# Graph layer on one core: two of eighty gathered tiles copied by columns out of SBUF, window sums one chunk earlier, tail in the middle

## Chip, cores and metric

One core of a Trainium2 chip runs one launch. The metric is the device time of a launch in microseconds. All data are float32.

## What is computed

`h = relu(layernorm(x))` for 12500 nodes of 64 features. Then one message for each of 212500 edges, which are sorted by `dst`, a mean over the messages of a node, and a projection:

```
msg = relu(concat(h[src], edge_x) @ W_pre + b_pre)      # 128 -> 128
z   = segment_sum(msg, dst) / max(deg, 1)
out = x + where(deg > 0, relu(z @ W_up + b_up) + h, h)  # 128 -> 64
```

## The kernel before, in words

**Tiles and chunks.** A tile is 128 edges, a chunk is four tiles (J = 4), there are 415 chunks and a tail of 20 edges. Fifteen chunks come first (FIRST), the other 400 in 20 bodies of 20 chunks. Body 0 stands alone; VectorE, TensorE and ScalarE or SyncE then run bodies 1 to 19 in loops with a register as index. VectorE and TensorE have two such loops, of bodies 1 to 9 and 10 to 19, and between them they count misplaced edges. `comb` is a ring of ten chunk buffers: half of each row is `h[src]`, the other half the edge's own features.

**Gathers.** `h` is computed in `nodes` (SBUF, node p*97+k on partition p, the last 84 nodes in an extra column block) and stored to `h_table` in DRAM. POOL gathers a tile with one indirect DMA (L462), when TensorE has turned the chunk that used the buffer nine chunks earlier (L482). In bodies 1 to 19 three tiles of the eighty (chunks 3, 10 and 17, the fourth tile of each) are not gathered by POOL but fetched row by row with plain DMAs, 52 rows by SyncE's queue and 76 by ScalarE's (`fetch_rows`, L271 to L275). Each row's address is a register, loaded 28 or fewer at a time (L266) from a table that SyncE brings into SBUF.

**A chunk.** TensorE turns four tiles into PSUM (`turn`, L625), VectorE copies them to SBUF (`evacuate`, L876), TensorE multiplies them with `w_pre` (`multiply`, L631), VectorE takes the maximum with -b_pre (`message`, L882; the bias comes back at the projection), and TensorE multiplies the messages with a one-hot of `dst` less the chunk's base node (`sum_window`, L641; one-hot made at L869). VectorE adds the window of 64 nodes to the accumulator `acc` in SBUF (`add_window`, L892, L895, L897) at a column offset loaded into a register (L886). The order is written out by hand. In the step of chunk n TensorE does turn(n), multiply(n-1), sum(n-2); VectorE does one_hot(n), evacuate(n), message(n-1), add_window(n-2). Every two groups of five chunks 300 finished nodes are staged (L918), projected (L649, L650), finished (L903 to L922) and stored.

**Queues.** Every engine runs its own instructions in order, and so does each sequencer: loading registers, address arithmetic, waits and DMA issues all stand in the engine's one stream. SyncE's queue loads the edge features of each chunk (L289), the indices, the row offsets (L375), its share of the rows and the parts for the finish. In the profile an engine's name with a q (DVEq) marks what its sequencer does alone.

**The end.** The tail's 20 edges are gathered, turned, multiplied and added after the loops (L702 to L714, L995 to L1004), ScalarE stages the last 500 nodes (L555), and two projections of 250 nodes follow.

Of the kernel before, what the change touches and what calls it, by code (L numbers as in the profile page):

```python
# [5 lines left out]
def gnn_kernel(nc, x, src, dst, edge, W_pre, b_pre, W_up, b_up, out):  # L6
# [3 lines left out]
    N, D = x.shape  # L10
# [27 lines left out]
    MIDDLE = BODIES // 2  # L38
    PAIRS = RAW // 2
# [28 lines left out]

    NK = N // P
# [13 lines left out]
    EXTRA = (N - LOOP_FIN * FIN) // (2 * NP)  # L83
    G_FIN = N // (2 * NP)
    assert LOOP_FIN * FIN + EXTRA * 2 * NP == N and G_FIN * 2 * NP == N and LOOP_FIN == SB // 2 * BODIES and FS * FP == FIN
# [22 lines left out]
    edge_chunks = edge[0:TAIL0, :].rearrange("(c p j) f -> c p j f", p=P, j=J)  # L108
    row_chunks = src[FIRST * CHUNK:TAIL0].rearrange("(i c e) -> i c e", i=BODIES, c=SC)[:, ROW_U[0]::ROW_U[1] - ROW_U[0], :]
# [4 lines left out]
    row_table = nc.dram_tensor("row_table", [BODIES, ROW_TILES * P], i32)  # L114
    h_bytes = h_table[:, :].rearrange("n f -> (n f)").bitcast(mybir.dt.uint8)
    h_main = h_table[0:MAIN, :].rearrange("(p k) f -> p k f", k=NK)

    with ExitStack() as ctx:
# [3 lines left out]
        def sem(name):  # L122
# [14 lines left out]

        nodes = sb("nodes", [P, NK + 1, D])
        stats = sb("stats", [P, NK + 1, 6])
# [25 lines left out]
        row_src = sb("row_src", [BODIES, ROW_TILES, CHUNK], i32)  # L165
        row_off = sb("row_off", [BODIES, ROW_TILES, P], i32)
        row_at = [sb(f"row_at{r}", [1, P], i32) for r in range(ROW_TILES)]
        onehot = [sb(f"onehot{k}", [P, J, WIN]) for k in range(U)]
# [10 lines left out]
        tail_onehot = sb("tail_onehot", [TAIL, WIN])  # L179

# [6 lines left out]
        more_sums = [sums, sb("more_sums", [P, 2, FIN])]  # L187
        x_part, h_part, res = ([sb(f"{name}{k}", [NP, FS * D]) for k in range(2)] for name in ("x_part", "h_part", "res"))
        xh, upd = sb("xh", [NP, FS * D]), sb("upd", [NP, FS * D])
        assert EXTRA == 2  # L190
        more_x, more_h, more_xh, more_res = (
            [sb(f"more_{name}{e}", [NP, 2, D]) for e in range(EXTRA)] for name in ("x", "h", "xh", "res"))
# [12 lines left out]
        more_ps = [bank[6], bank[0]]  # L205
# [25 lines left out]
        idx_loads_begun, gathers_begun = sem("idx_loads_begun"), sem("gathers_begun")  # L231
        turned, evacuated, multiplied = sem("turned"), sem("evacuated"), sem("multiplied")
        msg_ready, onehot_ready, summed, added = sem("msg_ready"), sem("onehot_ready"), sem("summed"), sem("added")
        deg_summed, deg_added = sem("deg_summed"), sem("deg_added")
        tail_h_in = sem("tail_h_in")
# [14 lines left out]
        DONE = CHUNKS + 1  # L250
# [10 lines left out]

        def after_loop(e):
            return LOOP_FIN * FIN + e * 2 * NP
# [16 lines left out]
        def _(sp):  # L280
# [34 lines left out]
            sp.dma_start(row_src[:, :, :], row_chunks).then_inc(row_src_in, 16)  # L315
# [28 lines left out]
            sp.wait_ge(row_off_made, 1)  # L344
# [17 lines left out]
            def load_more():  # L362
                sp.wait_ge(h_stored, 16 * (len(PIECES) + 1))
                for e in range(EXTRA):
                    sp.dma_start(more_x[e][:, :, :], nodes_of(x, after_loop(e), NP)).then_inc(more_in, 16)
                    sp.dma_start(more_h[e][:, :, :], nodes_of(h_table, after_loop(e), NP)).then_inc(more_in, 16)

            def load_rows_at(i, r):
# [6 lines left out]
                sp.dma_start(row_at[r][:, :], row_table[bass.ds(i, 1), r * P:(r + 1) * P]).then_inc(row_at_in[r], 16)  # L375

# [14 lines left out]
            def load_body(i):  # L391
                first = isinstance(i, int) and i == 0
                for t in range(SB):
                    if t % 2 == 0:
                        load_next_idx(SB // 2 * i + t // 2, t // 2)
                    for u in range(t * U, (t + 1) * U):
# [5 lines left out]
                        rows_part(i, u)  # L402
                    if t == 0 and first:
# [9 lines left out]
            load_body(0)  # L413
            sp.wait_ge(row_table_stored, 16)
            load_body(1)
# [7 lines left out]
            for e in range(EXTRA):  # L423
                sp.wait_ge(more_ready, e + 1)
                sp.dma_start(nodes_of(out, after_loop(e), NP), more_res[e][:, :, :]).then_inc(more_stored, 16)
# [4 lines left out]
            sp.wait_ge(more_stored, 16 * EXTRA)  # L430
# [17 lines left out]
        def _(pool):  # L448
# [24 lines left out]
            for n in range(RAW, FIRST):  # L473
                pool.wait_ge(turned, n - (RING - 1))
                gather(n % RING, h_table, first_idx[:, n // U, n % U, :])
            def gather_body(i, with_rows):
# [35 lines left out]
        def _(act):  # L512
# [76 lines left out]
            for e in range(EXTRA):  # L589
                stage(after_loop(e), more_sums[e])  # L590
# [480 lines left out]
```

## Time and profile before

| | us |
|---|---|
| three runs | 2035.95, 2037.03, 2037.93 |
| median | 2037.03 |
| the profiled execution | 2036.56 |
| its span, first to last instruction | 2034.8 |
| POOL busy | 1523.9 |
| TensorE matmuls busy | 1365.5 |
| VectorE busy | 1209.5 |
| ScalarE busy (its queue's DMA issues not counted) | 57.7 |

A busy time counts what an engine computes; register loads, address operations, waits and DMA issues are not in it. "Idle before" is the time the engine had nothing to do before an instruction, with what ended it; "issue" means that nothing the profile shows was waited for.

### The profile page before, as it was taken

To read this page: it belongs to the slowest core of one execution; us is meant where nothing else is said; L and a number is where in the kernel's file an instruction comes from. 1 tells how busy PE (TensorE), PEld (TensorE's weight loads), DVE (VectorE), ACT (ScalarE), POOL (GpSimd) and SP (SyncE) were. 2 spreads that over 40 slices of the span, in tenths; PEclk is the share of its full clock that TensorE was granted. 3 is DMA by queue.
4 is the path that set the end of the run, shared out by engine and by line. 5 is a ranking of instruction groups with operands and counts; after the bars stand their busy time and mean duration, and the time that the engine had idled before them with its cause. 6 is when DMAs were issued, how large, how long until landed. Compare 5 with 4: busy or idle time off the path is not lost.

```text
span 2034.8 us, 46744 instructions
## 1 busy us (share of the span) xinstructions
PE 1365.5 (67%) x8994; PEld 1318.9 (65%) x8994; DVE 1209.5 (59%) x2992; ACT 57.7 (3%) x107; POOL 1523.9 (75%) x1612
## 2 busy tenths in 40 slices
PE   1876666766676676766657576767767766766676
PEld 0866666666676676666656576667766766666665
DVE  7855555555556565655666565555555656565565
ACT  6500000000000000000000000000000000000000
POOL 7777777777777777777777777777777777777775
PEclk9878888777868777778878877787787778787778
DMA  6422232323222222223223322232323222222321
GB/s 182 96 57 59 59 63 59 62 57 66 62 61 60 61 60 61 59 61 60 60 58 63 62 62 62 59 62 59 67 59 62 60 61 60 62 62 60 62 56 28
DMA packets 381003, 129.78 MB, mean 64 GB/s; under 512 B 353526, under 2 KB 353869, under 8 KB 380601
## 3 DMA queue, kind: packets, MB, share of 16 engines
q1 hardware_dynamic: 320692, 73.29, 17.2%
q0 software_dynamic: 51328, 52.63, 12.2%
q14 instruction: 305, 2.50, 0.4%
q10 hardware_dynamic: 8664, 1.13, 0.3%
q8 instruction: 14, 0.23, 0.1%
HBM read 120.45 MB, written 6.43 MB: 62 GB/s over the span
## 4 chain that ended last, share of the span: by engine, by line
POOL 65%; issue 22%; DMA 6%; PE 4%; DVE 2%; POOLq 1%; ACT 1%; DVEq 0%; SPq 0%; ACTq 0%
POOL comb L462 65%; DMA comb<-h_table,src_idx 6%; PE bank L625 2%; PE bank L631 1%; ACT nodes L527 1%; PE bank L641 1%; DVE stats L760 1%; POOLq L482 1%; POOLq L460 0%; PE bank L649 0%; PE bank L650 0%; DMA nodes<-in_x_dram 0%; DVE nodes L770 0%; DVE e_stats L760 0%; DVE acc L822 0%
## 5 line engine op out<-in xcount | busy, mean ns | idle before, releaser
L462 POOL DMA_INDIRECT comb<-h_table,src_idx x1543 | 1462.8, 948 | 470.9 <-issue 459.0
L625 PE MATMUL bank<-ident,comb 128*128 128x128 f32 x1660 | 335.2, 337 | 609.4 <-DMA comb<-h_table,src_idx 587.6
L625 PEld LDWEIGHTS bank<-ident,comb 128*128 128x128 f32 x1660 | 226.4, 173 | 651.5 <-issue 419.2
L631 PE MATMUL bank<-w_pre,comb_t 128*128 128x128 f32 x3320 | 601.8, 342 | 29.8 <-ACT comb_t L550 26.9
L631 PEld LDWEIGHTS bank<-w_pre,comb_t 128*128 128x128 f32 x3320 | 561.4, 255 | 32.7 <-issue 24.6
L876 DVE COPY comb_t<-bank 128x512 f32<-128x512 f32 x400 | 275.6, 689 | 460.3 <-PE bank L625 455.4
L641 PEld LDWEIGHTS bank<-onehot,msg 128*128 128x128 f32 x3320 | 534.6, 244 | 1.9 <-DVE msg L882 1.8
L641 PE MATMUL bank<-onehot,msg 128*128 128x64 f32 x3320 | 532.5, 317 | 1.4 <-DVE msg L882 1.4
L882 DVE TENSOR_TENSOR msg<-bank,b_neg 128x512 f32<-128x512 f32 x415 | 286.0, 689 | 199.3 <-PE bank L631 194.9
L892 DVE TENSOR_REDUCE deg_win<-onehot 128x64 f32<-128x256 f32 x415 | 244.0, 588 | 51.8 <-issue 12.1
L869 DVE TENSOR_TENSOR onehot<-bank,rel_cols 128x256 f32<-128x256 f32 x415 | 172.9, 417 | 52.5 <-issue 52.5
L895 DVE TENSOR_TENSOR acc<-acc,bank 128x64 f32 x415 | 88.7, 214 | 28.7 <-PE bank L641 26.2
L897 DVE TENSOR_TENSOR acc<-acc,deg_win 128x64 f32 x415 | 94.7, 228 | 4.4
L584 ACT ACTIVATE comb_t<-bank 128x20 f32<-128x20 f32 x1 | 0.2, 188 | 1927.3 <-PE bank L705 1927.3
L649 PE MATMUL bank<-w_up,sums 128*75 128x65 f32 x324 | 52.6, 258 | 2.7 <-ACT sums L555 2.7
L650 PE MATMUL bank<-b_last,sums 128*75 128x65 f32 x324 | 52.0, 256 | 0.0
L462 POOL DMA_INDIRECT comb<-in_x_dram,first_idx x40 | 39.9, 997 | 13.9 <-issue 11.9
L649 PEld LDWEIGHTS bank<-w_up,sums 128*75 128x75 f32 x324 | 41.7, 174 | 2.8 <-issue 2.8
L650 PEld LDWEIGHTS bank<-b_last,sums 128*75 128x75 f32 x324 | 41.4, 173 | 0.0
L462 POOL DMA_INDIRECT comb<-h_table,first_idx x20 | 19.3, 964 | 7.6 <-issue 5.8
L527 ACT ACTIVATE nodes<-nodes,shift,rstd 128x64 f32<-128x64 f32 x68 | 23.0, 425 | 3.3 <-DVE shift L790 3.3
L517 ACT ACTIVATE acc<-zeros 128x2257 f32<-128x2257 f32 (+4 forms) x10 | 22.9, 2304 | 0.0
(101 smaller groups left out, 174.2 us busy)
## 6 DMA issues: line engine op xcount, KB each, us to landing
comb<-h_table ACTq DMA_DIRECT2D x4332, 0.2 KB
comb<-in_edge_attr_dram SPq DMA_DIRECT2D x415, 128.0 KB
comb<-h_table SPq DMA_DIRECT2D x2964, 0.2 KB
comb<-h_table,src_idx POOLq DMA_INDIRECT x1543
x_part<-in_x_dram SPq DMA_DIRECT2D x40, 75.0 KB
h_part<-h_table SPq DMA_DIRECT2D x40, 75.0 KB
out_dram<-res SPq DMA_DIRECT2D x40, 75.0 KB
nodes<-in_x_dram SPq DMA_DIRECT2D x3, 768.0 KB, 10.2
```

The costliest lines, as they stand in the source:

```text
L462: pool.indirect_dma_start(out=comb[k][:, j, 0:D], out_offset=None, in_=table[:, :], in_offset=bass.IndirectOffsetOnAxis(ap=index[:, j:j + ...
L625: last = pe.transpose(ps_t[k % 2][:, j * P:(j + 1) * P], comb[k][:, j, :], ident[:, :])
L631: last = pe.matmul(ps_m[k % 2][:, j * F:(j + 1) * F], comb_t[k % 2][:, j, :], w_pre[:, :], start=True, stop=True)
L641: last = pe.matmul(ps_w[k % 2][:, 0:WIN], msg[k % 2][:, j, :], onehot[k % U][:, j, :], start=(j == 0), stop=(j == J - 1))
L649: pe.matmul(o, own[:, 0, q, :], w_up[:, :], start=True, stop=False)
L650: last = pe.matmul(o, own[:, 1, q, :], b_last[:, :], start=False, stop=True)
L869: dve.tensor_tensor(onehot[k % U][:, :, :], ps_iota.unsqueeze(1).broadcast_to([P, J, WIN]), rel.unsqueeze(2).broadcast_to([P, J, WIN]), AL ...
L876: dve.tensor_copy(comb_t[k % 2][:, :, :], ps_t[k % 2][:, :].rearrange("p (j e) -> p j e", j=J)).then_inc(evacuated, 1)
L882: dve.tensor_tensor(msg[k % 2][:, :, :], ps_m[k % 2][:, :].rearrange("p (j f) -> p j f", j=J), b_neg[:, :].unsqueeze(1).broadcast_to([P, J ...
L892: dve.tensor_reduce(deg_win[:, :], onehot[k % U][:, :, :].rearrange("p j w -> p w j"), AX.X, ALU.add).then_inc(deg_summed, 1)
L895: dve.tensor_tensor(z, z, ps_w[k % 2][:, 0:WIN], ALU.add).then_inc(added, 1)
L897: dve.tensor_tensor(deg, deg, deg_win[:, :], ALU.add).then_inc(deg_added, 1)
```

## The change

In bodies 1 to 19 two more tiles (the fourth of chunks 11 and 18) are no longer gathered by POOL. For these, `nodes` is turned in SBUF: during body 0 TensorE transposes it in 49 blocks of 128 columns (two nodes' features one above the other) and ScalarE copies the result back in 13 pieces. After that one node's `h` is half of one column of `nodes`. VectorE works out for every source of these tiles the column and the half (`columns_of_sources`, once), and SyncE stores both as small tables and loads a body's share before it is used. In each looped body VectorE loads the 256 column numbers into registers, eight at a time, and copies 256 single columns, 16 in each of the chunks 0 to 15. One instruction then zeroes the half that isn't meant (`choose_half`), and TensorE multiplies the tile from there: its edge half with the lower half of `w_pre` (64 rows), and the chosen columns with `w_twice`, the upper half of `w_pre` twice.

The step of chunk n becomes turn(n), sum(n-1), multiply(n) on TensorE and one_hot(n), evacuate(n), add_window(n-1), message(n) on VectorE; the finish stands ahead of the evacuation, the staging too. The tail's edges are computed between the two loops, with buffers of their own, their gather by POOL ahead of body 0. At the end 400 nodes are projected before the last chunk's sum and 100 after it, straight from `acc`.

```diff
+    COL_U = (11, 18)
+    COL_AT = (range(0, 8), range(8, 16))
+    COL_AHEAD = (1, 8)
+    COL_TILES, COL_LOAD = len(COL_U), 8
+    COL_PART = P // len(COL_AT[0])
...
+                        if u in COL_AHEAD and not first:
+                            load_cols_at(i, COL_AHEAD.index(u))
...
                         gather((U + u) % RING, h_table, src_idx[k][:, u % (2 * U), :],
-                               ROW_J if with_rows and u in ROW_U else J)
+                               ROW_J if with_rows and u in ROW_U + COL_U else J)
...
+            for t in range(TURNS):
+                act.wait_ge(nodes_turned, t + 1)
+                first, past = 4 * t * P, min(4 * (t + 1), PAIRS_OF_ROWS) * P
+                act.activation(node_cols[:, first:past], ps_n[:, 0:past - first], ACT.Copy).then_inc(nodes_swapped, 1)
...
+            def multiply_cols(n, k, c, uses):
+
+                pe.wait_ge(evacuated, n + 1)
+                for j in range(J - 1):
+                    pe.matmul(ps_m[k % 2][:, j * F:(j + 1) * F], comb_t[k % 2][:, j, :], w_pre[:, :], start=True, stop=True)
+                o = ps_m[k % 2][:, ROW_J * F:J * F]
+                pe.matmul(o, comb_t[k % 2][D:F, ROW_J, :], w_pre[D:F, :], start=True, stop=False)
+                pe.wait_ge(col_h_made[c], uses)
+                pe.matmul(o, col_h[c][:, :], w_twice[:, :], start=False, stop=True).then_inc(multiplied, 1)
...
                         turn(n, k % RING, uses)
-                    multiply(n - 1, k - 1)
-                    sum_window(n - 2, k - 2)
-                    if u % (2 * U) == U + 3:
+                    sum_window(n - 1, k - 1)
+                    if u in COL_U and not first:
+                        multiply_cols(n, k, COL_U.index(u), i)
+                    else:
+                        multiply(n, k)
...
+            def load_places(i, u, part):
+
+                for c, at in enumerate(COL_AT):
+                    if u in at:
+                        if u == at[0] and part == 0:
+                            dve.wait_ge(col_at_in[c], 32 * i)
+                            dve.sem_inc(cols_begun, 1)
+                        first = COL_PART * (u - at[0]) + COL_LOAD * part
+                        places = nc.values_load_multi_w_load_instructions(
+                            col_at[c][0:1, first:first + COL_LOAD], engines=[mybir.EngineType.DVE], min_val=0,
+                            max_val=PAIRS_OF_ROWS * P - 1, skip_runtime_bounds_check_because="the sources are nodes")[1]
+                        return [(c, e, place) for e, place in zip(range(first, first + COL_LOAD), places)]
+                return []
+
+            def copy_columns(columns):
+                for c, e, place in columns:
+                    copied = dve.tensor_copy(col[c][:, e:e + 1], node_cols[:, bass.ds(place, 1)])
+                    if e == P - 1:
+                        copied.then_inc(cols_copied[c], 1)
+
+            def choose_half(i, c):
+                dve.wait_ge(cols_copied[c], i)
+                dve.scalar_tensor_tensor(out=col_h[c][:, :], in0=col_half[c][:, :], scalar=own_half[:, 0:1], in1=col[c][:, :],
+                                         op0=ALU.is_equal, op1=ALU.mult).then_inc(col_h_made[c], 1)
...
             def body(i):
+                with_cols = not isinstance(i, int)
                 for u in range(SC):
                     n, k = SC * i + (FIRST + u), FIRST + u
                     one_hot(n, k)
+                    if with_cols and u in COL_U:
+                        choose_half(i, COL_U.index(u))
+                    if u % (2 * U) == U + 3:
+                        finish(2 * i + u // (2 * U), u // (2 * U), i + 1)
+                    if u % (2 * U) == U + 1:
+                        stage(2 * i + u // (2 * U), n - 1)
                     evacuate(n, k)
-                    if u % (2 * U) == U + 2:
-                        stage(2 * i + u // (2 * U), n - 2)
-                    message(n - 1, k - 1)
-                    add_window(n - 2, k - 2)
-                    if u % (2 * U) == U + 4:
-                        finish(2 * i + u // (2 * U), u // (2 * U), i + 1)
+                    columns = load_places(i, u, 0) if with_cols else []
+                    add_window(n - 1, k - 1)
+                    message(n, k)
+                    for part in range(1, COL_PART // COL_LOAD if with_cols else 0):
+                        columns += load_places(i, u, part)
+                    copy_columns(columns)
...
+            dve.tensor_copy(tail_comb_t[:, :], ps_tail_t).then_inc(tail_evacuated, 1)
+            dve.wait_ge(tail_multiplied, 1)
+            dve.tensor_tensor(tail_msg[:, :], ps_tail_m, b_neg[0:TAIL, :], ALU.max).then_inc(tail_msg_ready, 1)
```

## Rows read from the trace of the kernel before

**Rows 1.** The page: busy us, share and instructions of each engine.

```profile
PE 1365.5 (67%) x8994; PEld 1318.9 (65%) x8994; DVE 1209.5 (59%) x2992; ACT 57.7 (3%) x107; POOL 1523.9 (75%) x1612
```

**Rows 2.** The page: shares of the chain that ended last, by engine.

```profile
POOL 65%; issue 22%; DMA 6%; PE 4%; DVE 2%; POOLq 1%; ACT 1%; DVEq 0%; SPq 0%; ACTq 0%
```

**Rows 3.** The page: costliest groups; busy us, mean ns, idle before and its releaser.

```profile
L462 POOL DMA_INDIRECT comb<-h_table,src_idx x1543 | 1462.8, 948 | 470.9 <-issue 459.0
```

**Rows 4.** Waits: who waited for whom, us in total, times, longest; SyncE's queue last.

```profile
PE bank L625 <- DMA comb<-h_table,src_idx: 587.6, 309, 4.4
...
DVE comb_t L876 <- PE bank L625: 455.4, 279, 3.8
...
DVE msg L882 <- PE bank L631: 194.9, 303, 6.7
DVE onehot L869 <- issue: 52.5, 27, 3.4
...
SPq L289 <- PE bank L625: 184.1, 120, 7.6
```

**Rows 5.** Lines of ScalarE's queue: count, ns min/median/max, first and last start us.

```profile
L266 ACTq TENSOR_LOAD <-row_at x171: 1528/1909/2234, 154.9 to 1994.3; - x171
...
L592 ACTq TENSOR_LOAD <-n_outside x1: 468/468/468, 2026.7 to 2026.7; - x1
```

**Rows 6.** Timeline of ScalarE's queue from 1000 us: start us, us, what.

```profile
1000.64 9.36 ACTq L274 DMA_DIRECT2D comb<-h_table  x28
```

**Rows 7.** Lines of VectorE and its sequencer (DVEq): ns min/median/max, first and last start.

```profile
L886 DVEq FUSED_REGOPS  x453: 53/190/206, 58.9 to 2024.3; - x151
L886 DVEq TENSOR_LOAD <-base_ok x415: 299/305/548, 58.3 to 2023.9; - x139
...
L897 DVEq FUSED_REGOPS  x415: 57/57/77, 60.2 to 2025.3; - x139
```

**Rows 8.** Timeline of VectorE from 1018.5 us.

```profile
1018.54 0.69 DVE L882 TENSOR_TENSOR msg<-bank,b_neg 128x512 f32<-128x512 f32 x1 [1.02 <-PE bank L631]
1019.37 0.59 DVE L892 TENSOR_REDUCE deg_win<-onehot 128x64 f32<-128x256 f32 x1
...
1020.09 0.23 DVE L897 TENSOR_TENSOR acc<-acc,deg_win 128x64 f32 x1
1020.24 0.42 DVE L869 TENSOR_TENSOR onehot<-bank,rel_cols 128x256 f32<-128x256 f32 x1
1020.57 0.68 DVE L876 COPY comb_t<-bank 128x512 f32<-128x512 f32 x1
```

**Rows 9.** Timeline of VectorE between the two loops, from 1059 us.

```profile
1060.06 0.14 DVE L970 TENSOR_SCALAR tail_out<-tail_rel 20x1 f32<-20x1 f32 x1
1060.13 0.13 DVE L971 TENSOR_SCALAR tail_out<-tail_rel 20x1 f32<-20x1 f32 x1
...
1067.01 0.41 DVE L869 TENSOR_TENSOR onehot<-bank,rel_cols 128x256 f32<-128x256 f32 x1
```

**Rows 10.** Timeline of TensorE in the stretch from 1000 to 1012 us.

```profile
1003.34 1.91 PE L631 MATMUL bank<-w_pre,comb_t 128*128 128x128 f32 x8
...
1007.52 1.06 PE L631 MATMUL bank<-w_pre,comb_t 128*128 128x128 f32 x8
```

**Rows 11.** Timeline of VectorE: a finish, from its first step to the next one-hot.

```profile
1010.30 0.41 DVE L922 TENSOR_TENSOR xh<-x_part,h_part 75x256 f32<-75x256 f32 x1
...
1012.12 0.41 DVE L869 TENSOR_TENSOR onehot<-bank,rel_cols 128x256 f32<-128x256 f32 x1
```

**Rows 12.** Timeline of SyncE's queue from 1043 us.

```profile
1043.83 0.55 SPq L289 DMA_DIRECT2D comb<-in_edge_attr_dram  x1
```

**Rows 13.** Timeline of the end: ScalarE's staging of the last nodes.

```profile
2026.69 0.62 ACT L555 ACTIVATE sums<-acc 128x500 f32<-128x500 f32 x1 [5.37 <-DVE acc L1004]
```

**Rows 14.** Lines of VectorE's two loops: count, ns min/median/max, first and last start us.

```profile
L964 DVEq COMPARE_BRANCH  x9: 55/63/72, 287.3 to 1059.4; - x9
...
L989 DVEq COMPARE_BRANCH  x10: 55/63/63, 1155.1 to 2022.3; - x10
```

More of the change, by code:

```diff
@@ L66, in gnn_kernel @@
     assert len(SP_PARTS) == SC and all((U + u) % RING not in (U - 1, RING - 1) for u in ROW_U)
+    COL_U = (11, 18)
[3 more added lines that the diff above has]
+    COL_PART = P // len(COL_AT[0])
+    assert all(len(at) * COL_PART == P and at[-1] < u for at, u in zip(COL_AT, COL_U))
+    assert len({(U + u) % RING for u in ROW_U + COL_U} | {U - 1, RING - 1}) == ROW_TILES + COL_TILES + 2
     NK = N // P
@@ L138, in gnn_kernel @@
         nodes = sb("nodes", [P, NK + 1, D])
+        PAIRS_OF_ROWS = (NK + 1) // 2
+        TURNS = -(-PAIRS_OF_ROWS // 4)
+        TURN_AT = [*range(0, U + 1), *range(U + 4, 3 * U + 1)]
+        assert len(TURN_AT) == TURNS
+        assert PAIRS_OF_ROWS * 2 == NK + 1 and 2 * D == P
+        node_cols = nodes[:, :, :].rearrange("p k f -> p (k f)")
         stats = sb("stats", [P, NK + 1, 6])
@@ L422, in _ @@
             store_result(LOOP_FIN - 1, 1)
-            for e in range(EXTRA):
+            for e in range(2):
                 sp.wait_ge(more_ready, e + 1)
-                sp.dma_start(nodes_of(out, after_loop(e), NP), more_res[e][:, :, :]).then_inc(more_stored, 16)
+                sp.dma_start(nodes_of(out, MORE0[e], MP, MORE[e]), more_res[e][:, :, :]).then_inc(more_stored, 16)
             flag = sp.value_load(n_outside[0:1, 0:1], min_val=0, max_val=FLAG_MAX)
@@ L673, in body @@
                     uses = SC // RING * i + (k // RING + 1)
-                    rows = [r for r in range(ROW_TILES) if (ROW_U[r] - u) % RING == 0]
-                    if rows and (not isinstance(i, int) or i > 0):
-                        r = rows[0]
-                        tiles = (SC // RING * J - 1) * i + (J * (k // RING + 1) + (0 if u >= ROW_U[r] else 1))
-                        if u == ROW_U[r]:
+                    first = isinstance(i, int) and i == 0
+                    less = [v for v in ROW_U + COL_U if (v - u) % RING == 0]
+                    if less and not first:
+                        tiles = (SC // RING * J - 1) * i + (J * (k // RING + 1) + (0 if u >= less[0] else 1))
+                        if u in ROW_U:
+                            r = ROW_U.index(u)
                             pe.wait_ge(rows_by_sp[r], ROW_BY_SP * i)
```

232 lines of the change are left out of this document (146 added, 86 removed).

## The prediction

> **What bounds the kernel now.** I read the busy shares first [rows 1]: POOL 75%, TensorE 67%, VectorE 59%, no engine full. The chain that ended last says which of them is on the path [rows 2]: 65% POOL at the gather line and 22% "issue", which is the time between gathers. The costliest groups [rows 3] price one gather: 948 ns busy and 470.9/1543 = 0.31 us before it, 1.25 us; 77 in a body of 20 chunks are 96.4 us. Nobody makes POOL wait. The list of waits [rows 4] shows who waits instead: TensorE 587.6 us for gathered rows, VectorE 455.4 us for TensorE's turn, 1.1 us a chunk.
>
> ScalarE's queue is the second bound. It has nine register loads in a body, 171 from 154.9 to 1994.3 us [rows 5]: 1839.4 us for 170 steps are 97.4 us a body. Inside are 228 row copies at 0.334 us (28 in 9.36 us, [rows 6]), six loads of 28 registers at the median of 1.91 us and three of 20 at the shortest, 1.53 us [rows 5]: 76.2 + 11.5 + 4.6 = 92.3 us, and the loop's branch, which on VectorE is 2.9 us (below). So this queue has next to no rest either. Of SyncE's queue 184.1 us are waits for TensorE [rows 4]: 9 us a body.
>
> **What VectorE's instructions cost where nobody makes it wait.** VectorE has two clocks: the engine that computes, and its sequencer, which decodes, loads registers and works out addresses, one instruction after another. Its sequencer needs 305 ns to load one register, 190 for the fused register operation behind that, and 57 for the operation that makes one address [rows 7]. From a message's start to the reduce's, with one such load between them, pass 0.83 us [rows 8], though the message keeps the engine for 0.69: there the sequencer is the slower. An address operation with the instruction that uses it shows between the end of the reduce (1019.37 + 0.59) and the addition that waits for it, at 1020.09: 0.13 us [rows 8]. Of these 57 ns are the operation, and 37 a hand-over on either side. The engine's side is the dearer one for wide tiles alone: after a one-hot of 256 columns the next starts 0.33 us later [rows 8], while static instructions on one column start 0.07 us apart [rows 9].
>
> **The change part by part, per looped body (19 of 20 have columns).**
> POOL: two gathers fewer, 75 x 1.25 = 93.9 us; worth 2.5 us, 47.5 us in all, if POOL stays the bound.
> VectorE, columns: 256 copies of one column, each with its own register, so each an address operation and a copy. Not in the trace. From below 0.07 us, the static pitch [rows 9]; from above 0.15, the step from the degree addition to the one-hot, which is such a pair with 64 columns before it [rows 8]. I take 0.13, the pair above, the nearest in kind. 256 x 0.13 = 33 us.
> VectorE, loads: 32 loads of 8 registers. One register costs 305 ns here; on ScalarE one costs 468 and twenty 1528 [rows 5], 56 ns a register. 305 + 7 x 56 = 0.70, with a hand-over 0.74 us. Bounds 0.34 (as one register) and 0.85 (the rate a third higher). 32 x 0.74 = 24 us. The code puts each load behind a wide instruction, which hides it from the engine but not from the sequencer.
> Both together are 57 us of sequencer time, against 1.1 + 0.5 us of waits per chunk [rows 4], 32 us a body.
>
> Now a loaded chunk (16 of 20), from the start of its evacuation: load 0.74; the register load to the reduce 0.83; reduce to degree addition 0.72; message 0.15 later, at 2.44 [rows 8]. The message now needs this chunk's multiplication: evacuation 0.69, hand-overs 0.1, eight matmuls 1.06 us at the granted 2.4 GHz or 1.91 at 1.2 [rows 10], so it starts at 2.44 or 2.70. Then load 0.74, 16 columns 2.08, one-hot pair 0.13, evacuation 0.34 later [rows 8]: 5.7 or 6.0 us. Between the two levels I take 5.8. An unloaded chunk: evacuation to reduce 0.83, degree addition 0.72, then the message when the multiplication is there, at 1.85 or 2.70, 0.60 and 0.34 to the next evacuation: 2.8 or 3.6, I take 3.1. The body: 16 x 5.8 = 92.8; 4 x 3.1 = 12.4; finish, now ahead of an evacuation, 2 x 1.8 = 3.6 (1010.30 to 1012.12, [rows 11]); staging 2 x 0.4 and the choice of halves 2 x 0.2, estimates from the step of 256 columns, 0.33, and of 64, 0.15 [rows 8]; waits for places 2 x 0.15; the loop's branch 2.9 (52.5 us of "issue" ahead of the one-hot, most of it in 18 branches, [rows 4]), so far covered by waits. Sum 113.2 us, where 96.4 is the present pace. VectorE becomes the bound.
>
> Edits with one answer, hidden by that or small: SyncE issues four more loads, 0.55 us each at most [rows 12], and waits for each chosen half about 3 us; it has 9 us of rest and the body grows. ScalarE's row copies then wait for slots. One more pair of matmuls in each column chunk is 0.5 us at most, two of eight in 1.91 [rows 10], of TensorE, which idles. Body 0 gains 49 transposes, 13 ScalarE copies and some 17 small VectorE steps, about 7 us, under the waits of a body that POOL still sets. In the first 15 chunks the message waits for its own chunk: I add 1 us. The tail leaves the end: there ScalarE's staging begins at 2026.69, 4.4 us behind the last branch [rows 13, 14], and waits for it. That saves 4 to 5 us and adds 3 to the pause in the middle. TensorE's summing first shortens the chain by a chunk, worth nothing where the sequencer sets the pace.
>
> **The sum.** The first looped body ends at 287.3 us [rows 14], so the loops begin 98 us earlier at 189; +1 = 190. 19 x 113.2 = 2151. The pause in the middle, 1059.4 to 1067.0 [rows 9, 14], was absorbed because POOL ran ahead; now it counts: 7.6 + 3 = 11. After the last branch 12.5 us now (2022.3, [rows 14], to the span's end at 2034.8), then 8. 2360 us of span. The profiled execution has 2036.56 us for a span of 2034.8, so +1.8; it lies 0.5 us under the median 2037.03. Prediction 2362 us.
> Ends: columns at 0.12, loads at 0.65, TensorE at the high level: a loaded chunk 5.35, body about 105, 2205 us. Loads at 0.85, columns at 0.15, all at the low level: 6.5, body 126, 2605 us; all three at once is unlikely, half of the way is 2490.
>
> **The rivals.**
> *Cheap loads (slower still, 2120 us).* If 8 registers load like one, 0.34 us, a loaded chunk is 5.0 us and the body 100.4: 190 + 1908 + 19 + 2. For it: the memory behind the load may answer once for all eight. Against: on ScalarE the load grows with the count.
> *Cheap columns (faster, 2010 us).* The mechanism is the address operation hidden beside the previous copy, so that a column costs VectorE 0.065 us. Its place is the end of 16 chunks. A loaded chunk is then 4.7 us and the body 95 us. It decides from where the body falls under 96.4, a pair of 0.065. Then POOL's 93.9 and ScalarE's 96 to 97 meet; ScalarE's fetch of a tile takes a third of its body, 32 us, of a slot's ten chunks, 47 us, so 15 us of lead can be used up before it binds, once from the start and once from the middle. VectorE's 95 us leave (96.4 - 95) x 19 = 27 us: 2036 - 27 + 3 - 4 = 2008, about 2010. Against: each copy has a register of its own and the sequencer's rows don't overlap each other.
> The Trainium skill (VectorE: DVE Perf Modes, "The TRN2 errata") gives a fixed 58 cycles plus the columns for an instruction from SBUF to SBUF, as an estimate 61 ns for one column. The static pitch agrees, but it prices the engine; by it the sum would be this rival's.
> *The change doesn't pay (same, 2033 us).* Columns cheap as before, but ScalarE's queue, already at 97.0, keeps the body there; only the shorter end is left.
>
> **How the numbers follow.** Forecast 0.82, cheap loads 0.08, cheap columns 0.06, no effect 0.04. A measurement of this kernel can tell 0.2%, 4 us. Faster 0.06, same 0.04, slower 0.90. The range runs from the forecast's lower end, lowered a little into the cheap-load case, to half way to its upper end: 2175 to 2490.
>
> **What would show it.** Right: POOL waits for TensorE's turn, VectorE tops the chain with much "issue", VectorE's register loads of 8 last about 0.7 us, single-column copies start 0.13 us apart, TensorE's wait is for VectorE's evacuation, the body's branches lie 113 us apart. Wrong: copies 0.07 us apart, POOL still without waits, bodies of 94 to 97 us; then the pair's price is the step that failed. Loads of 0.35 us and bodies of 100 us: only the load's price.

## The result, and the profile of the changed kernel

The changed kernel takes 2392.23 us (median of 4 runs, 2388.85 to 2398.64), the kernel before 2037.48 us beside it (2035.95 to 2040.13): a ratio of 1.1744, 95% interval 1.1729 to 1.1758. The profiled execution took 2398.64 us for a span of 2396.8 us.

The page of the changed kernel: busy us by engine, the chain that ended last by engine, and the costly groups (busy us, mean ns, idle before and its main releaser):

```profile
PE 1762.9 (74%) x9123; PEld 1571.0 (66%) x9123; DVE 1793.1 (75%) x7913; ACT 65.3 (3%) x119; POOL 1488.1 (62%) x1574
...
DVE 32%; PE 31%; issue 21%; DVEq 12%; POOL 4%; ACT 1%; DMA 0%; POOLq 0%; SPq 0%; ACTq 0%
...
L518 POOL DMA_INDIRECT comb<-h_table,src_idx x1505 | 1427.9, 949 | 823.8 <-issue 458.2
...
L998 DVE COPY col<-nodes 128x1 f32 x4864 | 571.2, 154 | 29.8 <-issue 18.5
```

POOL led the chain with 65% [rows 2]; it is left with 4%. A gather costs what it did (949 ns, 948 in [rows 3]), 38 are gone, and its idle time grew by 352.9 us (823.8 against 470.9), which is waiting. VectorE and TensorE share the chain. The list of waits of the changed kernel shows between whom (us in total, times, longest):

```profile
PE bank L686 <- DVE comb_t L1019: 444.9, 290, 5.4
POOL comb L518 <- PE bank L680: 293.9, 161, 8.4
DVE deg_win L1035 <- issue: 208.9, 307, 1.1
DVE msg L1025 <- PE bank L686: 159.1, 260, 6.8
...
DVE msg L1025 <- PE bank L698: 59.4, 38, 2.2
```

TensorE no longer waits 587.6 us for gathered rows [rows 4] but for VectorE's evacuation. VectorE stands before its message (L1025) for TensorE's multiplication, and before its reduce (L1035) for nothing but its own sequencer. One loaded chunk of the changed kernel, from evacuation to evacuation (start us, us, what):

```profile
1400.84 0.68 DVE L1019 COPY comb_t<-bank 128x512 f32<-128x512 f32 x1
1402.25 0.60 DVE L1035 TENSOR_REDUCE deg_win<-onehot 128x64 f32<-128x256 f32 x1 [0.73 <-issue]
...
1403.68 0.69 DVE L1025 TENSOR_TENSOR msg<-bank,b_neg 128x512 f32<-128x512 f32 x1 [0.46 <-PE bank L686]
1404.42 1.87 DVE L998 COPY col<-nodes 128x1 f32 x16
1406.27 0.42 DVE L1012 TENSOR_TENSOR onehot<-bank,rel_cols 128x256 f32<-128x256 f32 x1
1406.81 0.69 DVE L1019 COPY comb_t<-bank 128x512 f32<-128x512 f32 x1
```

It is 5.97 us. The 16 copies last 1.87, so, with 0.154 for the last one, (1.87 - 0.154)/15 = 0.114 us from one start to the next. Two lines of the sequencer in the changed kernel (count, ns min/median/max, first and last start us):

```profile
L990 DVEq TENSOR_LOAD <-col_at x608: 591/597/790, 192.7 to 2370.6; - x152
```

```profile
L998 DVEq FUSED_REGOPS  x4864: 46/46/53, 196.0 to 2372.9; - x195
```

The loops' ends, to be set against [rows 14], and the beginning of the first one in the line of its register move:

```profile
L1115 DVEq COMPARE_BRANCH  x9: 60/68/72, 305.5 to 1226.3; - x9
L1115 DVEq MOVE  x1: 50/50/50, 190.2 to 190.2; - x1
```

```profile
L1153 DVEq COMPARE_BRANCH  x10: 60/68/68, 1349.6 to 2390.2; - x10
L1153 DVEq MOVE  x1: 47/47/47, 1236.7 to 1236.7; - x1
```

Loops from 190.2 to 1226.3 and from 1236.7 to 2390.2 us are 2189.6 us for 19 bodies, 115.2 us each, where 96.4 was the pace. The granted clock fell too. The stretches of the two loops, first in the changed kernel, then in the kernel before (stretch, length, busy us and count by engine, granted clock as a share, DMA share, GB/s):

```profile
312.00:1226.00 914.00, 679.78 (x3468) 603.99 (x3466) 690.54 (x3114) 0.00 (x0) 577.27 (x609) 0.67 0.27 52
1350.00:2390.00 1040.00, 783.75 (x3922) 697.28 (x3923) 779.97 (x3510) 0.00 (x0) 607.04 (x640) 0.65 0.25 49
```

```profile
300.00:1059.00 759.00, 519.93 (x3396) 502.55 (x3396) 441.65 (x1036) 0.00 (x0) 574.32 (x606) 0.78 0.29 61
1155.00:2022.00 867.00, 598.94 (x3905) 579.75 (x3905) 506.64 (x1188) 0.19 (x1) 652.34 (x689) 0.78 0.29 60
```

0.65 of full speed is a mix of the two levels with more of 1.2 than of 2.4 GHz; 0.78 had more of the higher one.

### The profile page after: what moved, and what is told of

It is laid out like the page before. It is cut to its first block, busy times and chain, and to the rows that moved or that the text cites. A ratio compares the mean times of both kernels' runs of the same rounds, so it can differ in the third digit from the quotient of the medians.

```text
span 2396.8 us, 57652 instructions
## 1 busy us (share of the span) xinstructions
PE 1762.9 (74%) x9123; PEld 1571.0 (66%) x9123; DVE 1793.1 (75%) x7913; ACT 65.3 (3%) x119; POOL 1488.1 (62%) x1574
## 4 chain that ended last, share of the span: by engine, by line
DVE 32%; PE 31%; issue 21%; DVEq 12%; POOL 4%; ACT 1%; DMA 0%; POOLq 0%; SPq 0%; ACTq 0%
PE bank L686 21%; DVE col L998 14%; DVEq L990 8%; DVE msg L1025 6%; DVE comb_t L1019 4%; POOL comb L518 4%; PE bank L713 3%; DVEq L1029 2%; PE bank L694 2%; PE bank L680 1%; DVE onehot L1012 1%; PE bank L698 1%; PE bank L696 1%; DVE acc L1040 1%; PE bank L721 1%
## 5 line engine op out<-in xcount | busy, mean ns | idle before, releaser
L518 POOL DMA_INDIRECT comb<-h_table,src_idx x1505 | 1427.9, 949 | 823.8 <-issue 458.2
L686 PE MATMUL bank<-w_pre,comb_t 128*128 128x128 f32 x3016 | 652.5, 384 | 480.8 <-DVE comb_t L1019 444.9
L686 PEld LDWEIGHTS bank<-w_pre,comb_t 128*128 128x128 f32 x3016 | 555.6, 276 | 531.4 <-DVE comb_t L1019 492.7
L713 PEld LDWEIGHTS bank<-onehot,msg 128*128 128x128 f32 x3320 | 588.1, 266 | 163.7 <-DVE msg L1025 147.3
L713 PE MATMUL bank<-onehot,msg 128*128 128x64 f32 x3320 | 645.4, 358 | 47.7 <-DVE msg L1025 46.1
L998 DVE COPY col<-nodes 128x1 f32 x4864 | 571.2, 154 | 29.8 <-issue 18.5
L1025 DVE TENSOR_TENSOR msg<-bank,b_neg 128x512 f32<-128x512 f32 x415 | 286.3, 690 | 222.1 <-PE bank L686 159.1
L680 PE MATMUL bank<-ident,comb 128*128 128x128 f32 x1660 | 392.4, 384 | 21.5 <-DMA comb<-h_table,src_idx 11.5
L1035 DVE TENSOR_REDUCE deg_win<-onehot 128x64 f32<-128x256 f32 x415 | 246.3, 593 | 212.7 <-issue 208.9
L680 PEld LDWEIGHTS bank<-ident,comb 128*128 128x128 f32 x1660 | 313.3, 207 | 24.4 <-issue 13.1
L1019 DVE COPY comb_t<-bank 128x512 f32<-128x512 f32 x400 | 272.8, 682 | 43.5 <-PE bank L680 41.5
L1040 DVE TENSOR_TENSOR acc<-acc,deg_win 128x64 f32 x415 | 96.6, 233 | 7.2
L694 PE MATMUL bank<-w_pre,comb_t 128*128 128x128 f32 x228 | 51.1, 382 | 58.3 <-DVE comb_t L1019 58.3
L694 PEld LDWEIGHTS bank<-w_pre,comb_t 128*128 128x128 f32 x228 | 41.1, 265 | 64.2 <-DVE comb_t L1019 64.2
L720 PEld LDWEIGHTS bank<-w_up,sums 128*75 128x75 f32 x320 | 59.0, 232 | 0.0
L698 PE MATMUL bank<-w_twice,col_h 128*128 128x128 f32 x76 | 27.6, 462 | 0.0
```

Source lines behind the costliest of these rows:

```text
L518: pool.indirect_dma_start(out=comb[k][:, j, 0:D], out_offset=None, in_=table[:, :], in_offset=bass.IndirectOffsetOnAxis(ap=index[:, j:j + ...
L680: last = pe.transpose(ps_t[k % 2][:, j * P:(j + 1) * P], comb[k][:, j, :], ident[:, :])
L686: last = pe.matmul(ps_m[k % 2][:, j * F:(j + 1) * F], comb_t[k % 2][:, j, :], w_pre[:, :], start=True, stop=True)
L694: pe.matmul(ps_m[k % 2][:, j * F:(j + 1) * F], comb_t[k % 2][:, j, :], w_pre[:, :], start=True, stop=True)
L713: last = pe.matmul(ps_w[k % 2][:, 0:WIN], msg[k % 2][:, j, :], onehot[k % U][:, j, :], start=(j == 0), stop=(j == J - 1))
L998: copied = dve.tensor_copy(col[c][:, e:e + 1], node_cols[:, bass.ds(place, 1)])
```

## Experiments

All are edits of the changed kernel, each timed against the kernel before on the same chip. In these series the kernel before took between 2035.2 and 2039.0 us, so the ratios compare runs of different series to 0.2%, and a few us between their medians say nothing. "Body" is the distance of VectorE's loop branches; times of chunks are taken from one evacuation's start to the next, as means over 18 bodies, one of which contains the pause between the loops.

### The order alone, and the columns alone

**e1_order_only.** Everything of the change but the columns: POOL gathers the two tiles again.

```diff
-                          ROW_J if with_rows and u in ROW_U + COL_U else J)
+                          ROW_J if with_rows and u in ROW_U else J)
...
-                    if u in COL_U and not first:
+                    if False:
...
-                with_cols = not isinstance(i, int)
+                with_cols = False
```

> All of the change but the columns: POOL gathers the two tiles again, VectorE loads no places and copies none; the new order, the turned nodes and the tail in the middle stay. Theory 1 (the sequencer's time for loads and columns sets the pace): the body is back at POOL's 96.4 us, total 2025 to 2040. Theory 2 (the new order costs it, since a message now waits for its own chunk's multiplication at the low clock): the body stays over 100 us, total over 2100.

Measured 2035.09 us, ratio 0.9983 (0.9973 to 0.9992), body 96.4 us. As theory 1 had it, the new order, the turned nodes and the moved tail together cost nothing, though VectorE's message already waits for TensorE here:

```profile
DVE comb_t L1019 <- PE bank L680: 377.1, 244, 6.3
DVE msg L1025 <- PE bank L686: 295.3, 365, 6.8
```

These waits lie in time that VectorE has left over, since POOL sets 96.4 us.

**e6_old_order.** The columns stay; the order of a chunk goes back, with staging and finish in their old places.

```diff
-                    sum_window(n - 1, k - 1)
-                    multiply(n, k)
+                    multiply(n - 1, k - 1)
+                    sum_window(n - 2, k - 2)
...
-                    add_window(n - 1, k - 1)
-                    message(n, k)
+                    message(n - 1, k - 1)
+                    add_window(n - 2, k - 2)
```

> Columns kept, but TensorE and VectorE go through a chunk in the order of the kernel before (multiply n-1, sum n-2; message n-1, add n-2). Theory A (loads and copies fill VectorE's sequencer in every order, and what the new order adds is a wait of VectorE for TensorE's multiplication of the same chunk, about 0.5 us in a loaded chunk: 5.6 us become about 5.1, body 104 to 106 us, 2170 to 2220 us). Rival B (the order costs nothing, as it did without columns; the loads and copies alone make the 115.8 us body): 2370 to 2400 us.

Measured 2127.54 us, ratio 1.0454 (1.0437 to 1.0472), body 101 us: even shorter than theory A had it, and 265 us under the changed kernel. The four kernels make a table (the one at the upper left is the kernel before, which has no turned nodes and its tail at the end; by e1 these are worth a few us at most):

| us | order of before | new order |
|---|---|---|
| no columns | 2037 | 2035 |
| columns | 2128 | 2392 |

The columns cost 90 us in the old order, the order costs nothing without columns, and together they cost 355. Neither alone is the cause. The waits of VectorE in e6_old_order and one of its loaded chunks show where the difference lies:

```profile
DVE col L1001 <- issue: 182.6, 371, 0.9
...
DVE comb_t L1022 <- PE bank L680: 26.3, 22, 2.6
DVE msg L1028 <- PE bank L686: 19.4, 25, 6.4
DVE msg L1028 <- PE bank L698: 8.1, 10, 0.8
...
DVE deg_win L1038 <- issue: 4.9, 24, 0.5
```

```profile
1440.70 0.68 DVE L1022 COPY comb_t<-bank 128x512 f32<-128x512 f32 x1
1441.29 0.68 DVE L1028 TENSOR_TENSOR msg<-bank,b_neg 128x512 f32<-128x512 f32 x1
1442.04 0.60 DVE L1038 TENSOR_REDUCE deg_win<-onehot 128x64 f32<-128x256 f32 x1
...
1443.53 1.87 DVE L1001 COPY col<-nodes 128x1 f32 x16 [0.52 <-issue]
1445.38 0.42 DVE L1015 TENSOR_TENSOR onehot<-bank,rel_cols 128x256 f32<-128x256 f32 x1
1445.72 0.68 DVE L1022 COPY comb_t<-bank 128x512 f32<-128x512 f32 x1
```

This chunk is 5.02 us. Evacuation and message follow each other without a pause, and their 1.27 us of computing cover the sequencer's loads of eight places and of the window's base. In the new order the reduce stands behind the evacuation and needs the base at once, so the load shows (deg_win 208.9 us of issue against 4.9), and the message waits for this chunk's multiplication (159.1 + 59.4 against 19.4 + 8.1 us). In return the second load of places hides under the message (18.5 us of issue ahead of the copies against 182.6). Net: 204.0 + 191.0 + 15.2 (comb_t, 41.5 against 26.3) - 164.1 = 246 us of the 273 that lie between the two profiled executions (2396.8 and 2123.9 us of span); VectorE's busy time takes up the rest (1793.1 against 1764.3 us on the pages).

The granted clock is a smaller part of it. In the loops of e6_old_order it was 0.68 and 0.71, in the changed kernel 0.67 and 0.65. That is some 7% more of the time at the lower level, where a chunk's multiplication lasts 0.85 us longer [rows 10]; over the 380 messages of the looped bodies it makes, as an estimate, some 24 of the 191 us. It was not tested by itself.

**e10_copies_first.** In the new order the second load and the copies stand ahead of the message, in the time in which TensorE multiplies.

```diff
                     add_window(n - 1, k - 1)
-                    message(n, k)
                     for part in range(1, COL_PART // COL_LOAD if with_cols else 0):
                         columns += load_places(i, u, part)
                     copy_columns(columns)
+                    message(n, k)
```

> The changed kernel with one thing moved: on VectorE the second load of places and the 16 copies stand before the message and no longer behind it, so they lie in the time in which TensorE multiplies the chunk that VectorE has just evacuated. Theory A (265 us of the change's 355 us are VectorE standing still for TensorE's multiplication of the same chunk, while its copies wait behind): that wait goes, the loaded chunk is VectorE's own work alone, about 5.1 us as in the kernel with the old order, body 101 to 104 us, 2120 to 2180 us. Rival B (the new order costs by something else than this wait, such as TensorE's sum ahead of its multiplication): above 2300 us.

Measured 2305.68 us, ratio 1.132 (1.1303 to 1.1338), body 111 us. Theory A, that the wait before the message is the order's whole cost, fell: 87 of the 265 us come back, and the time lies where rival B had it. The waits of e10_copies_first (first TensorE's, then VectorE's):

```profile
PE bank L713 <- DVE msg L1025: 477.0, 319, 3.5
...
DVE col L998 <- issue: 176.7, 361, 0.5
DVE deg_win L1035 <- issue: 73.3, 123, 1.1
DVE acc L1038 <- PE bank L713: 68.7, 140, 1.3
DVE msg L1025 <- PE bank L686: 63.9, 68, 6.8
```

VectorE's wait for the multiplication shrinks, but TensorE now stands 477.0 us for the later message, its sum and then its multiplication start late, and VectorE waits for the sum. The four chunks without copies, which the edit can't help, stay as they were: with the loop's branch they take 21.4 us of a body, 21.6 in the changed kernel, 16.5 in the old order. The 16 loaded ones take 89.9, against 94.3 and 85.0. So of what still separates this kernel from the old order half lies in chunks without any columns.

### What of the columns costs

**e7_one_of_eight.** All loads stay; of each eight copies one keeps its register, seven read a fixed column (the two tiles of a body hold other nodes than the reference's).

```diff
-  copied = dve.tensor_copy(col[c][:, e:e + 1], node_cols[:, bass.ds(place, 1)])
+  src_at = bass.ds(place, 1) if e % COL_LOAD == COL_LOAD - 1 else slice(5 * e, 5 * e + 1)
+  copied = dve.tensor_copy(col[c][:, e:e + 1], node_cols[:, src_at])
```

> All loads of eight registers kept, only the last copy of each eight takes its place from a register, the seven others are from fixed columns (so two messages tiles of twenty are not the reference's). Per loaded chunk the loads stay at 1.25 us and 14 of 16 copies fall from 0.114 to 0.061 us. Theory A (VectorE's sequencer work adds up with its waits): 16 loaded chunks shorter by 0.75 us, body about 104 us, 2150 to 2200 us. Rival B (TensorE at the lower clock sets the loaded chunk and VectorE's copies lie beside it): above 2300 us. Rival C (the compiler drops the seven unused registers of each load, which then costs 0.3 us): body 96.4 us, 2030 us.

Measured 2038.39 us, ratio 1.0015 (1.0002 to 1.0028): below every figure of theory A. The number is near rival C's, but not for its reason; the lines of e7_one_of_eight show the loads of eight in full length, and the address operations at one in eight:

```profile
L990 DVEq TENSOR_LOAD <-col_at x608: 593/598/805, 193.9 to 2012.6; - x152
```

```profile
L999 DVE COPY col<-nodes x4864: 134/144/155, 197.7 to 2014.2; 128x1 f32<-128x1 f32 x171, 128x1 f32 x24
L999 DVEq FUSED_REGOPS  x608: 46/46/53, 197.9 to 2013.8; - x152
```

One group of copies of e7_one_of_eight on the timeline:

```profile
1506.94 1.05 DVE L999 COPY col<-nodes 128x1 f32<-128x1 f32 x16
```

Sixteen copies take 1.05 us, (1.05 - 0.144)/15 = 0.060 us apart. So 32 loads of 0.6 us a body alone are no loss that shows in the time, although VectorE's reduce still stands 164.4 us for its sequencer: the body is set by ScalarE's queue again, which is 65% of the chain. What lifts VectorE above that pace is the address operation in front of each copy. It costs twice: 0.82 us of copying, and the sequencer's lead. With fixed columns the sequencer is through while the copies still run: its next load begins 0.05 us behind the start of the last copy, as the median of the chunks, where the changed kernel has 0.34. So more of the loads that follow is hidden. The loaded chunks fall from 5.9 to 4.7 us (16 of them with one finish 75.5 us, against 94.3), more than the 0.82, and the body stops at 97.

**e8_eight_sums.** One register a load (half the load's time), and 16 address operations, place plus 0 to 7 (again other nodes in the two tiles).

```diff
-  col_at[c][0:1, first:first + COL_LOAD]
+  col_at[c][0:1, first:first + 1]
...
-  node_cols[:, bass.ds(place, 1)]
+  node_cols[:, bass.ds(place + e % COL_LOAD, 1)]
```

> One register is loaded per eight copies (0.305 us instead of 0.60), and every copy computes its own address from it (place plus 0 to 7, so the two tiles are not the reference's). If the address operations are one for each copy (16 of 0.046 us a chunk), the copies stay 0.114 apart and only the loads are cheaper: 0.6 us less in 16 loaded chunks, body 106 us, 2190 to 2230 us. Rival (loads are what matters, copies lie beside TensorE): the same 106 us from the loads alone but without any stretch of copies 0.114 apart. Rival (the compiler takes one address operation for eight): body 96.4, 2030 us, as in the kernel with one register for eight copies.

Measured 2332.4 us, ratio 1.1475 (1.1442 to 1.1508), above all of the expectation. The lines of e8_eight_sums:

```profile
L991 DVEq TENSOR_LOAD <-col_at x608: 301/306/432, 192.6 to 2295.8; - x152
```

```profile
L999 DVEq FUSED_REGOPS  x4864: 46/57/64, 196.0 to 2298.0; - x195
```

The 32 loads of a body save 32 x 0.291 = 9.3 us of the sequencer's time. The half of them behind the message was hidden already (18.5 us of issue ahead of the copies, 18.7 now). Where the load did show, the reduce's wait falls from 208.9 to 117.1 us, 4.8 a body, but the message now waits 209.7 + 62.5 us for TensorE (159.1 + 59.4 before the edit), which takes 2.8 of it back. The address operation grew from 46 to 57 ns; sixteen copies still span 1.73 us from first start to last, where they spanned 1.72. 3.1 us a body are gained. Taken from the changed kernel, 14 of 16 address operations are worth 354 us (e7_one_of_eight), as far as the pace of the other queues lets it show, and half of the loads' time 60.

**e4_static_copies and e5_one_register.** Fixed columns for all copies, and one register for each eight copies (both with other nodes in the two tiles).

```diff
-  node_cols[:, bass.ds(place, 1)]
+  node_cols[:, 5 * e:5 * e + 1]
```

```diff
-  col_at[c][0:1, first:first + COL_LOAD]
+  col_at[c][0:1, first:first + 1]
-  return [(c, e, place) for e, place in zip(range(first, first + COL_LOAD), places)]
+  return [(c, e, places[0]) for e in range(first, first + COL_LOAD)]
```

> The 256 copies of a body stay, but from fixed columns: no address operation; the loads of places stay (the messages of two tiles are not the reference's). Theory 1: a copy costs 0.065 instead of 0.114 us, 12.5 us less a body, total near 2155. Rival (the copies' cost is the engine's own, 0.154 us each): no change, 2390.

> Each of the 32 loads of a body brings one register instead of eight, and eight copies use it (the messages of two tiles are not the reference's); the address operations stay. Theory 1: a load lasts 0.31 instead of 0.60 us; the second load of a chunk is worth 0.29 us, the first only where the message isn't waiting for TensorE anyway: 4.6 to 9.3 us a body, total 2215 to 2305. Rival (a load behind a wide instruction is hidden): 2385 to 2395.

Measured 2028.97 us (0.9959, 0.9945 to 0.9973) and 2032.43 us (0.9966, 0.9952 to 0.998). Both expectations, and their rivals, missed for one reason: I had not seen that the compiler leaves out what repeats. In e4 nobody uses the places and their loads are gone from the trace; in e5 eight copies share one address operation. Both took away more than was meant, and so showed first what e7 and e8 then separated.

### What a cheaper column could give at most

**e2_no_columns.** No loads, no copies; the two tiles are computed from a constant.

```diff
-                    columns = load_places(i, u, 0) if with_cols else []
-                    copy_columns(columns)
...
+                dve.memset(col[c][:, :], 0.5)
```

> POOL gathers two tiles fewer as in the changed kernel, but VectorE neither loads places nor copies columns (a constant tile takes their place, so the messages of these tiles are not the reference's). What the removed gathers are worth when columns are free. Theory 1 with ScalarE's queue as second bound: its 97 us a body hold, total 2015 to 2030. Rival (POOL alone was the bound): 93.9 us a body, total 1985.

Measured 2028.64 us, ratio 0.9947 (0.9931 to 0.9964). Theory 1 held: POOL has two gathers fewer and its own branches come 94.8 us apart, but VectorE's and ScalarE's stay at 96.3 and 96.6. The chain of e2_no_columns by engine:

```profile
ACTq 71%; issue 19%; PE 3%; POOL 3%; DVE 3%; ACT 1%; DMA 1%; DVEq 0%; SPq 0%; POOLq 0%
```

**e3_less_scalar and e12_two_sp_loads.** As e2, with four rows of each row tile moved from ScalarE's queue to SyncE's (56 and 72); in e12 SyncE loads up to 32 addresses at a time, which makes six loads a body and not eight (114 and 152 in the traces).

```diff
-    ROW_SP = 52
+    ROW_SP = 56
```

and in e12_two_sp_loads besides

```diff
-                    loaded = end = max(c for c in cuts[q + 1:most + 1] if c - cuts[q] <= ROW_LOAD)
+                    loaded = end = max(c for c in cuts[q + 1:most + 1] if c - cuts[q] <= 32)
```

> No loads and no copies (a constant tile in place of the two), as in the kernel without columns, and ScalarE issues 72 rows by address in a body in place of 76. Theory A (ScalarE's queue at 96.6 us holds the body once POOL has two gathers fewer): it falls by 4 rows and POOL's 75 gathers decide, body about 94.5 us, 1990 to 2000 us. Rival B (TensorE or VectorE hold the body at 96 us too): 2025 to 2035 us.

> The kernel without loads and copies and with 56 of 128 rows by SP, as the one that came out at 2073 us, but SP takes its addresses in two loads a tile again (32 and 24) in place of three (24, 24, 8). Theory A (in the kernel with three loads SP's queue held the body at 99.6 us through its third load and the rows that came late behind it; ScalarE's queue is the bound at 52 rows): body 94.5 to 95.5 us, POOL's 75 gathers decide, 1995 to 2015 us. Rival B (SP's rows themselves are too many at 56, whatever the loads): 2050 to 2075 us.

Measured 2073.0 us (1.0179, 1.0162 to 1.0196) and 2058.17 us (1.0113, 1.0098 to 1.0129). Theory A fell both times. In e3 its rival fell too, as the kernel got slower; in e12 rival B held, that 56 rows are too many for SyncE. The chain of e3_less_scalar:

```profile
SPq 45%; issue 21%; POOL 20%; PE 6%; DVE 4%; DMA 3%; ACT 1%; POOLq 0%; DVEq 0%
```

SyncE's queue now leads, with bodies of 99.6 and 98.9 us. The two loads more explain 15 of the 44 us by which e3 is above e2; the rows themselves are too many for it. Of the three feeders POOL's gathers take 96.4 us in the kernel before and ScalarE's queue 96.6 here, and SyncE's goes beyond both with twelve rows more a body. Taking work from one alone is worth about half a per cent. Whether the body would fall to POOL's 94 us with both queues relieved was not tried.

### A part of the change that pays

**e13_one_tile and e11_one_tile_52.** One column tile a body (eight copies and one load of eight a chunk), the order of before, 56 rows (with e12's loads) and 52 rows by SyncE.

```diff
-    COL_U = (11, 18)
-    COL_AT = (range(0, 8), range(8, 16))
-    COL_AHEAD = (1, 8)
+    COL_U = (18,)
+    COL_AT = (range(0, 16),)
+    COL_AHEAD = (8,)
```

> One column tile a body in place of two (eight copies and one load of eight registers a chunk), the order of the kernel before, 56 rows by SP with two loads a tile: POOL has 76 gathers (95.1 us). VectorE's loaded chunk is 5.05 less 0.6 less 8 x 0.114 = 3.55 us, no bound. Theory A (POOL decides once ScalarE has 72 rows): body 95.2 to 95.8 us, 2010 to 2025 us. Rival B (SP's queue cannot take 56 rows): 2050 to 2075 us. Rival C (one of the queues holds at 96.4): 2030 to 2037 us.

> One column tile a body, the order of the kernel before, SP's and ScalarE's rows as they were (52 and 76). VectorE's loaded chunks were 3.5 to 4.1 us in the kernel with 56 rows, so VectorE has slack; POOL has 76 gathers. Theory A (ScalarE's queue at 96.4 to 96.7 us a body holds, as it did without any loads and copies): 2028 to 2034 us, at best 0.3 per cent faster than before. Rival B (the shift of rows to SP was neutral, and what made 2038 us was the columns): 2036 to 2040 us. Rival C (POOL's one gather fewer is gained in full, 19 x 1.25 us): 2012 us.

Measured 2038.58 us (1.0016, 1.0007 to 1.0025) and 2026.27 us (2025.23 to 2029.52; ratio 0.9941, 0.9927 to 0.9954). The first is above the ranges of theory A and rival C and below that of B, the second 2 us below theory A's. e11_one_tile_52 is 0.6% faster than the kernel before and leaves nothing out. Its chain is ScalarE's again:

```profile
ACTq 71%; issue 19%; DVE 3%; PE 2%; POOL 2%; ACT 1%; DVEq 1%; DMA 1%; SPq 0%; POOLq 0%
```

Loaded chunks are 3.5 us where nothing else waits, VectorE has slack. The bodies are still 96.3 us. Most of the gain lies after the last loop, where 7.3 us follow VectorE's last branch (2020.4 to 2027.7) and not 12.5: the moved tail. That explains five of the 7 us between the profiled spans (2027.7 and 2034.8), and of the 12.7 between the medians; the rest was not told apart. The moved tail in the old order without any columns was not run, so it is not shown that the column tile itself gains anything.

## Why the prediction held, and where its steps were off

**The bound.** As forecast VectorE takes it, POOL waits for TensorE's turn, TensorE for the evacuation. The forecast's span was 2360 us and came out as 2396.8; the frame around the loops was right to 2 us: they begin at 190.2 (190), the middle is 10.4 (11), the end 6.6 (8). The 37 us are the body: 115.2 and not 113.2, nineteen times. The median, 2392, is 30 over the forecast.

**The loaded chunk, 5.8 us, was right in sum with four terms off, which is luck in part.** In the chunk shown above the copies up to the one-hot take 1.85, where 2.08 + 0.13 was forecast: a pair is 0.114 us, not 0.13. The load of eight lasts 0.597 us and not 0.70, but with the first address operation behind it the copies start 0.74 behind the message, as forecast. Against that the message starts 2.84 us behind the evacuation, where 2.44 (multiplication at 2.4 GHz) or 2.70 (at 1.2) was forecast, and the next evacuation comes 0.54 behind the one-hot, not 0.34. The granted clock, 0.78 in the loops before, was 0.65 to 0.67: I took a value between the levels, and it lay nearer the lower one. The first 16 chunks of a body, by my terms 92.8 + 1.8 (one finish) + 0.8 + 0.2 + 0.3 = 95.9 us, took 94.3.

**The unloaded chunk was the term mis-sized.** Four of them with a finish, a choice and the branch: 12.4 + 1.8 + 0.2 + 2.9 = 17.3 us forecast; 21.6 measured, 21.3 without the pause between the loops. Half of that miss is in chunk 16, 5.3 us where 3.1 was forecast. TensorE and then VectorE behind it, in the changed kernel (start us, us, what):

```profile
1333.91 2.08 PE L686 MATMUL bank<-w_pre,comb_t 128*128 128x128 f32 x8 [1.33 <-DVE comb_t L1019]
1335.78 0.44 PE L720 MATMUL bank<-w_up,sums 128*75 128x65 f32 x2
...
1337.78 1.06 PE L680 MATMUL bank<-ident,comb 128*128 128x128 f32 x4
1338.64 1.67 PE L713 MATMUL bank<-onehot,msg 128*128 128x64 f32 x8
1340.15 1.11 PE L686 MATMUL bank<-w_pre,comb_t 128*128 128x128 f32 x8
```

```profile
1338.88 0.69 DVE L1019 COPY comb_t<-bank 128x512 f32<-128x512 f32 x1 [1.84 <-PE bank L680]
...
1341.30 0.69 DVE L1025 TENSOR_TENSOR msg<-bank,b_neg 128x512 f32<-128x512 f32 x1 [0.47 <-PE bank L686]
```

The projection of the staged nodes, 2.0 us of TensorE here (1335.78 to 1337.78), stands between the multiplication and the next turn, and the evacuation waits for that turn: 1.5 us a body, 28.5 of the 41.5 us in the list. My sum had no term for the projection. And the step "at 1.85 or 2.70" held TensorE to its multiplication alone; but in the new order it sums first, and the message above starts 2.42 us behind the evacuation although the multiplication itself took 1.11. So too the column chunks: I put their extra pair of matmuls at 0.5 us of an idle TensorE, and the message behind it waits 59.4 us, 1.6 each of 38 times, where the message of another loaded chunk waits 0.2 to 0.5. e6_old_order takes some 5 us a body out of these four chunks.

**One step of the reasoning fell.** I wrote that TensorE's summing first is "worth nothing where the sequencer sets the pace". With the columns the new order costs 265 us: e6_old_order. In my sum its cost was there in part, in the message's start at 2.44 or 2.70, but put down to VectorE's sequencer; I did not work out the same columns in the old order, which would have shown it (5.0 us a chunk).

**The rivals.** Cheap columns: a pair of 0.065 was ruled out at 0.114; with 0.060 (e7, e4) VectorE indeed stops being the bound. The Trainium skill (VectorE: DVE Perf Modes, "The TRN2 errata") gives 58 cycles plus the columns for such a copy, an estimate of 61 ns, and the fixed copies agree with it, 0.060 us apart from start to start, though one by itself lasts 0.144; a copy with an address of its own doesn't, at 0.114, since the sequencer and not the engine sets that pace. That rival had POOL and ScalarE share the bound afterwards at 2010 us; e2, which has its columns for nothing, gives 2029, close to the 2033 of the last rival: ScalarE's queue, "at 97.0", holds. ScalarE's branches lay 97.0 us apart in the kernel before; my 97.4, from its loads, was a little high. Cheap loads: 0.597 us, not 0.34; e8, with loads of 0.306, comes to 2332, not 2120, so a cheaper load would have changed far less than I worked out, because the message's wait takes its place.

## What to carry to other kernels

A narrow instruction with an address from a register costs its sequencer slot, here more than the engine's own time: count these (256 a body at 0.114 us, 29 us) before counting bytes. Price an edit against the stream around it: a chunk's first load was hidden in one order, behind two wide instructions in a row, and stood bare in the other. Follow every engine through its whole stream too: a projection that TensorE had to do anyway cost VectorE no wait while its message was a chunk behind (e6_old_order), and 1.5 us a body when it was not. And before freeing the leading engine look at the next queue: here ScalarE's lay level with POOL's, and the version of this change with free columns was worth 0.5%.

## What the runs showed of the hardware beyond that

VectorE's sequencer gets ahead of the engine where its short instructions need no address: with fixed columns it began the next register load 0.05 us behind the start of the last copy (median), with addresses 0.34. A load of eight registers lasts 0.597 us, of one 0.306: 42 ns for each further register. The compiler shared one address operation among eight copies with the same register (608 in e5, 4864 in the changed kernel) and dropped loads nobody uses (none in e4), so an experiment on such costs has to be read by its counts in the trace. And the granted clock fell, 0.78 to 0.66, while TensorE's busy share rose from 67 to 74% on hardly more matmuls (9123 against 8994); what made it fall was not told apart. The busy share alone was not it: e4 had 74% too, with the same matmuls, and 0.78 in its loops.
